# Sampling kernel on 8 cores: tap weights as 32x32 tiles in two column tiles and banks, with one PSUM bank shared in return

## The chip, the cores and the metric

One Trainium2 chip, all 8 cores of it. Each core runs the same program for one of the 4 images and for 64 of its 128 output channels, which lie on 128 partitions as two halves of the pixels; the sampling is done for the whole image on each of the two cores that share it. The metric is the device time in microseconds of the slowest core, taken as the median of several executions.

## The reference

The input is `x`, (4, 128, 128, 128). A first part (attention on the last 32x32 patch, gated by an F test) changes that patch alone. The second part is a bottleneck with a deformable convolution. Cut to what matters here:

```python
y  = relu(group_norm(conv1x1(x, w1)))              # 32 channels
off = conv3x3(y, w_off)                            # 18 channels: (dy, dx) for each of 9 taps
# for every pixel and tap k: sample y bilinearly at (row + ky + dy, col + kx + dx)
sampled = corner(y0, x0, wy0*wx0) + corner(y0, x0+1, wy0*wx1) + corner(y0+1, x0, wy1*wx0) + corner(y0+1, x0+1, wy1*wx1)
z  = einsum("bckhw,ock->bohw", sampled, w_def)     # 32 -> 32 channels, summed over 9 taps
out = relu(group_norm(conv1x1(z + y, w3)) + x)     # 128 channels
```

## The kernel before

The program has two phases in a row and a third that runs only if an offset is larger than one. Phase 1 reads `x`, makes the 32-channel `y` and its statistics, and does the patch. Phase 2 is the deformable convolution and the output, and it is where nearly all of the change lies.

**Chunks, sets, slots, steps.** Phase 2 works through the image in `CHUNKS` = 8 chunks of 16 rows. The pixels of a chunk lie as 4 column strips of 28 columns (the four quadrants of 32 partitions) and 16 edge columns, 512 columns in all. A chunk has 9 **slots**, one for each tap; three slots (one `ky`) are a **set**, so there are 24 sets. For each slot, TensorE spreads the offsets over the partitions by two bf16 matmuls (`offsets`, L1043 into bank `ps_d` and L1045 into bank `ps_y`), ScalarE turns them into `away`, `ydown` and `ady` (`distance` L956, `fall` L961 and L962), VectorE makes `hat` (L1117) and three weight planes (L1133, L1127, L1125), GpSimd makes `hatp` (L901). With those planes TensorE samples: `sample`, L1081, 32x32 matmuls in f32 (32 rows, 32 columns of the array) into the 4 banks of `ps_v`. A set is sampled in two **steps**: an even one with the pair of blocks (0, 1) and an odd one with the pair (2, 3), so that there are 48 steps. ScalarE copies a step's `ps_v` to `vs` (`keep`, L968).

**Tap weights.** `add_taps`, L1055, multiplies `vs` by the tap weights and sums over the taps in `ps_sum`. The weight `wbd` is block-diagonal, 128x128, with the 32x32 tap matrix four times on the diagonal (and once more turned by a quadrant, for the blocks whose samples lie turned). A step has 6 such matmuls, and each is two instructions in the records, since f32 takes two.

**The side bank.** A seventh bank, `ps_side`, takes three things in each chunk, one after the other: the 3x3 offset convolution of a later chunk (`fill("conv")`, L1027 and L1032), and the final 1x1 convolution of the finished chunk in two halves (`fill("h", 0)` and `fill("h", 1)`, L1036, h for short). ScalarE drains each: `x36` (L940) or four pieces and two edges of `h_all` (L947, L949). The tables `CONV_STEP`, `H_STEP` and `uses` say at which step each is issued.

**The order on TensorE** in a step n is: `offsets` of a slot, `add_taps(n - 2)`, the side use if there is one, in even steps `offsets` of a second slot, `sample(n)`. VectorE adds `ps_sum` and `y` into `sums` (`add_up`, L1149 and L1151) after slot 5 + 9(t + 1), counts statistics of `h_all` and takes the offsets' maximum. SyncE's queue (SPq) brings for each chunk the cut offsets (`place_cuts`, L849), the shifted rows for the convolution (`load_shifted`, L827), and the strips for the samples (`load_strips`, L838). In every engine the order is the order of the code, and an instruction that waits holds up all behind it.

## Time and profile before

| | us |
|---|---|
| median of 3 runs | 496.13 |
| the runs | 496.68, 491.8, 496.13 |
| the profiled execution | 493.98 |
| its slowest core, first to last instruction | 492.1 |
| all its cores | 481.8 to 492.1 |

The page describes the slowest core (core 3) of one execution. The profiled execution's own time is 1.9 us over that core's span, and 2.15 us under the median. Phase 1 takes the first 163 us of the span, the start of phase 2 (its first offsets have to be brought by DMA) to about 217 us, the even run of chunks from there to 453 us, and the last norm and the output the rest. A matmul's duration in a row is that of one from start to end with its passage through the array, so that matmuls overlap; the time that a piece of work takes is read from start to next start.

### The profile page before, as it was taken

The page shows a single profiled execution, that of the slowest core. Times are in us where ns is not written, and L with a number is a line of the kernel's source. Part 1 is how long each engine was busy: PE and PEld are TensorE (multiplying, and loading weights), DVE is VectorE, ACT ScalarE, POOL GpSimd, SP SyncE. Part 2 cuts the span into 40 slices and gives each one's busy share as a digit, 9 for nine tenths or more (in the row PEclk, how much of TensorE's full clock was granted, in tenths as well). Part 3 has the DMA queues.
Part 4 walks back from the last instruction along what each step waited for, and adds up shares of the span by engine and source line. Part 5 has one row for each costly group of instructions (what it writes and reads, how often), then busy time and mean ns, then how long its engine had stood idle before and what let it go on. Part 6 is the DMA issues. An engine that isn't in the chain of part 4 may idle for free.

```text
span 492.1 us, 18600 instructions; the slowest of 8 cores (481.8 to 492.1 us)
## 1 busy us (share of the span) xinstructions
PE 391.5 (80%) x8232; PEld 252.6 (51%) x8232; DVE 320.9 (65%) x588; ACT 229.5 (47%) x506; POOL 120.8 (25%) x128
## 2 busy tenths in 40 slices
PE   0756979989564527999899999999999999999300
PEld 0223435434222102668668777677687777778100
DVE  0224647575366628969869789788797897871281
ACT  1301303213111415556756857767567568572280
POOL 5000000410020003616235253263362542420000
PEclk9995967878585655889999999999999999999655
DMA  8996999999800383082620802605308021000055
GB/s 224 309 321 205 291 322 279 295 306 278 242 2 1 66 191 54 21 168 51 124 51 20 164 4 55 130 7 116 65 20 162 6 65 26 5 3 5 0 144 200
DMA packets 60917, 61.48 MB, mean 125 GB/s; under 512 B 34032, under 2 KB 49456, under 8 KB 60320
## 3 DMA queue, kind: packets, MB, share of 16 engines
q1 hardware_dynamic: 59792, 56.97, 44.9%
q0 software_dynamic: 464, 2.79, 1.9%
q8 instruction: 66, 1.08, 0.9%
q10 hardware_dynamic: 576, 0.48, 0.4%
q14 instruction: 19, 0.16, 0.1%
HBM read 51.33 MB, written 6.46 MB: 117 GB/s over the span
## 4 chain that ended last, share of the span: by engine, by line
PE 47%; DVE 5%; ACT 5%; SPq 3%; issue 3%; POOL 1%; DMA 1%; POOLq 0%; DVEq 0%; ACTq 0%
PE ps_v L1081 20%; PE ps_sum L1055 14%; PE ps_d L1043 3%; PE ps_side L1036 3%; PE ps_side L1027 3%; PE ps_y L1045 3%; DVE h_all L1217 2%; SPq L849 2%; ACT h_all L947 1%; SPq L855 1%; ACT away L956 1%; ACT ady L962 1%; ACT ydown L961 1%; DVE xres L1163 0%; DMA pxd<-cuts 0%
## 5 line engine op out<-in xcount | busy, mean ns | idle before, releaser
L1081 PE MATMUL ps_v<-planes,xT 32*32 32x252 f32 (+5 forms) x5376 | 125.0, 305 | 0.3 <-issue 0.3
L1081 PEld LDWEIGHTS ps_v<-planes,xT 32*32 32x32 f32 x5376 | 97.7, 105 | 34.6 <-issue 14.5
L901 POOL TENSOR_SCALAR hatp<-hat 128x512 f32<-128x512 f32 x72 | 67.8, 942 | 193.5 <-DVE hat L1117 187.0
L1055 PEld LDWEIGHTS ps_sum<-vs,wbd 128*128 128x128 f32 x576 | 78.6, 193 | 7.5 <-issue 1.6
L1055 PE MATMUL ps_sum<-vs,wbd 128*128 128x140 f32 (+2 forms) x576 | 78.7, 287 | 1.2 <-issue 1.2
L956 ACT ACTIVATE away<-ps_d 128x512 f32<-128x512 f32 x72 | 43.4, 603 | 69.1 <-PE ps_d L1043 68.9
L1117 DVE TENSOR_SCALAR hat<-away 128x512 f32<-128x512 f32 x72 | 41.5, 576 | 48.7 <-ACT away L956 48.7
L1133 DVE SCALAR_TENSOR_TENSOR planes<-ydown,hat 128x512 f32<-128x512 f32 x72 | 65.7, 913 | 0.8 <-ACT ady L962 0.6
L1127 DVE SCALAR_TENSOR_TENSOR planes<-ady,hat 128x512 f32<-128x512 f32 x72 | 55.3, 768 | 0.0
L1125 DVE SCALAR_TENSOR_TENSOR planes<-ydown,hatp 128x512 f32<-128x512 f32 x72 | 49.5, 688 | 0.5 <-POOL hatp L901 0.5
L407 PE MATMUL ps_y<-xr,w_in 128*32 128x480 f32 x256 | 44.5, 730 | 5.3 <-issue 3.8
L968 ACT ACTIVATE vs<-ps_v 128x504 f32<-128x504 f32 (+1 forms) x96 | 42.8, 514 | 7.1 <-PE ps_v L1081 7.1
L961 ACT ACTIVATE ydown<-ps_y 128x512 f32<-128x512 f32 x72 | 43.0, 597 | 4.1 <-DVE planes L1125 3.5
L962 ACT ACTIVATE ady<-ps_y 128x512 f32<-128x512 f32 x72 | 43.6, 605 | 0.0
L1043 PE MATMUL ps_d<-pxd,sel 128*128 128x512 bf16 x72 | 29.2, 406 | 12.5 <-DMA pxd<-cuts 11.4
L531 DVE BATCH_NORM_STATS2 y2stat<-ps_y 128x6 f32<-128x480 f32 x32 | 21.1, 660 | 25.8 <-PE ps_y L407 25.6
L1045 PE MATMUL ps_y<-pyd,sel 128*128 128x512 bf16 x72 | 28.9, 401 | 3.8 <-ACT ady L962 2.9
L426 PE MATMUL ps_k<-patch,proj 128*32 128x512 f32 x32 | 18.7, 717 | 15.4 <-DMA others<-in_patches 15.4
L947 ACT ACTIVATE h_all<-ps_side 64x224 f32<-64x224 f32 x64 | 22.5, 351 | 14.4 <-PE ps_side L1036 13.8
L342 ACT ACTIVATE xres<-ps_y 128x256 f32<-128x256 f32 x16 | 6.2, 384 | 48.6 <-PE ps_y L416 48.6
L1027 PE MATMUL ps_side<-shifted,w 96*32 96x448 f32 x192 | 25.1, 619 | 3.1 <-ACT shifted L976 3.1
L319 POOL COPY shifted<-xres 32x2286 f32<-32x2286 f32 (+1 forms) x3 | 6.3, 2086 | 86.2 <-ACT xres L342 86.0
(216 smaller groups left out, 448.9 us busy)
## 6 DMA issues: line engine op xcount, KB each, us to landing
xr<-in_x SPq DMA_DIRECT2D x16, 1920.0 KB, 13.7
shifted<-xd_padded SPq DMA_DIRECT2D x21, 320.0 KB, 5.3
xres<-in_xown SPq DMA_DIRECT2D x16, 256.0 KB, 4.2
out<-h_all SPq DMA_DIRECT2D x14, 256.0 KB, 4.1
xw<-xd_padded SPq DMA_DIRECT2D x28, 80.0 KB, 3.6
xd_padded<-xres SPq DMA_DIRECT2D x4, 520.0 KB, 7.3
others<-in_patches SPq DMA_DIRECT2D x1, 1536.0 KB, 13.7
h_all<-in_sel POOLq DMA_DIRECT2D x1, 1152.0 KB, 8.0
```

The source lines that it names most:

```text
L407: mm = nc.tensor.matmul(ps_y2[IMG[b], h, 0:UNIT], wf, xr[:, j, b, h * UNIT:(h + 1) * UNIT], start=True, stop=True)
L901: in_turn(nc.gpsimd.tensor_scalar(hatp[:, s % 2, :], hat[:, s % 2, :], -1.0, 1.0, ALU.mult, ALU.mult), hatp_ready, s + 1)
L956: nc.scalar.activation(away[:, s % 2, :], ps_d[:, :], ACT.Abs).then_inc(away_ready, 1)
L961: nc.scalar.activation(ydown[:, s % 2, :], ps_y[:, :], ACT.Copy)
L962: nc.scalar.activation(ady[:, s % 2, :], ps_y[:, :], ACT.Abs).then_inc(y_ready, 1)
L1043: nc.tensor.matmul(ps_d[:, :], sel2[:, 0, k, :], pxd[:, t % 2, :], start=True, stop=True).then_inc(d_filled, 1)
L1045: nc.tensor.matmul(ps_y[:, :], sel2[:, 1, k, :], pyd[:, t % 2, :], start=True, stop=True).then_inc(y_filled, 1)
L1055: mm = nc.tensor.matmul(ps_sum[:, SUM_AT[g]:SUM_AT[g + 1]], wbd[:, TURN[g], K * ky + kx, :], vs[:, V_AT[g] + kx * WIDTHS[g]:V_AT[g] + (kx ...
L1081: mm = nc.tensor.matmul(out[IC * quad:IC * quad + IC], xT[part, t % 2, at + r * WINDOW:at + (r + 1) * WINDOW], moving, start=(r == i0 + ky ...
L1125: nc.vector.scalar_tensor_tensor(target, ydown[:, s % 2, :], 0.0, hatp[:, s % 2, :], ALU.max, ALU.mult).then_inc(planes_ready, 1)
L1127: nc.vector.scalar_tensor_tensor(target, ady[:, s % 2, :], -1.0, hat[:, s % 2, :], ALU.add, ALU.mult)
L1133: nc.vector.scalar_tensor_tensor(target, ydown[:, s % 2, :], 0.0, hat[:, s % 2, :], ALU.min, ALU.mult)
```

## The change

The tap weights become one 32x32 matrix for each tap, `wtap`, instead of the block-diagonal `wbd`. A set's samples, once all four blocks are copied, are multiplied by 24 matmuls of 32x32: 3 (`kx`) times 4 row tiles times 2 classes of columns. Class 0 is columns 0 to 231 (edge columns and block 0), whose samples lie on their own quadrant and go to bank 0 of `ps_sum`; class 1 is columns 232 to 511, turned by a quadrant, and goes to bank 1. Since `ps_sum` now has two banks, the side bank goes: `ps_side` is `ps_y`, and the three side uses of a chunk share it with the offsets. So a side use waits until ScalarE has read the last offsets from it (`y_ready`), and the next offsets' matmul into `ps_y` waits until ScalarE has drained the side use (`side_drained`). `vs` has two buffers. `add_taps(u)` now takes a whole set, in even steps only, behind the first slot's offsets and ahead of the second's, two steps later than before. Side uses stand in odd steps only: the convolution three steps earlier, the two h one and two steps later. `add_up` follows a slot later and in three operations instead of two; `count` moves from slot 0 to slot 5. SyncE requests the shifted rows ahead of the cut offsets. `wtap` has 144 KB where `wbd` had 1152 KB.

```diff
-TURN = (0, 1, 0, 1)
+TURN = (0, 1, 1, 0)
+COLUMNS_AT = (64, 232, 372, 0)
+REGULAR_AT = GROUP * EDGE
+CLASSES = ((0, 232, 0), (232, BANK, 1))
...
-CONV_STEP = lambda t: max(0, 2 * K * (t - 1) - 2)
-H_STEP = 2 * K + 2
+CONV_STEP = lambda t: max(0, 2 * K * (t - 1) - 5)
+H_STEP = 2 * K + 3
...
-ADD_AT = TAPS + 5
+ADD_AT = TAPS + 6
+COUNT_AT = 5
...
-        vs = sb("vs", [C, K * BANK])
+        vs = sb("vs", [C, 2, K, BANK])
...
-        ps_sum = ctx.enter_context(nc.psum_tensor("ps_sum", [C, BANK], F32))
+        ps_sum = ctx.enter_context(nc.psum_tensor("ps_sum", [C, len(CLASSES), BANK], F32))
...
-        ps_side = ctx.enter_context(nc.psum_tensor("ps_side", [C, BANK], F32))
+        ps_side = ps_y
...
                 for t in range(LAST):
+                    if t + 2 <= LAST:
+                        load_shifted(t + 2)
                     place_cuts(t + 1)
                     if t + 2 <= LAST:
-                        load_shifted(t + 2)
                         load_strips(t + 2)
...
                 def keep(n):
                     act.wait_ge(v_filled, n + 1)
-                    at_least(act, taps_added, n - 1)
+                    at_least(act, taps_added, n // 2 - 1)
...
+                placed = {"y": 0, "side": 0}
+
                 def fill(use):
                     (kind, n), t = use
                     at_least(pe, side_drained, NUMBER[use] - 1)
+                    at_least(pe, y_ready, placed["y"])
+                    placed["side"] = NUMBER[use]
...
                     at_least(pe, y_ready, s)
+                    at_least(pe, side_drained, placed["side"])
+                    placed["y"] = s + 1
                     nc.tensor.matmul(ps_y[:, :], sel2[:, 1, k, :], pyd[:, t % 2, :], start=True, stop=True).then_inc(y_filled, 1)
 
-                def add_taps(n):
-                    u, pair = divmod(n, 2)
+                def add_taps(u):
                     t, ky = divmod(u, K)
-                    pe.wait_ge(v_kept, n + 1)
-                    if ky == 0 and pair == 0:
+                    pe.wait_ge(v_kept, 2 * u + 2)
+                    if ky == 0:
                         at_least(pe, sums_ready, t)
-                    for g in PAIRS[pair]:
-                        for kx in range(K):
-                            mm = nc.tensor.matmul(ps_sum[:, SUM_AT[g]:SUM_AT[g + 1]], wbd[:, TURN[g], K * ky + kx, :],
-                                                  vs[:, V_AT[g] + kx * WIDTHS[g]:V_AT[g] + (kx + 1) * WIDTHS[g]],
-                                                  start=(ky == 0 and kx == 0 and g == 0), stop=False, skip_group_check=True)
+                    for kx in range(K):
+                        for r in range(4):
+                            for c, (lo, hi, turn) in enumerate(CLASSES):
+                                part, quad = slice(IC * r, IC * r + IC), (r - turn) % 4
+                                mm = nc.tensor.matmul(ps_sum[IC * quad:IC * quad + IC, c, lo:hi], wtap[part, K * ky + kx, :], vs[part, u % 2, kx, lo:hi],
+                                                      start=(ky == 0 and kx == 0), stop=False, skip_group_check=True)
                     mm.then_inc(taps_added, 1)
...
-                    if n >= 2:
-                        add_taps(n - 2)
+                    if n % 2 == 0 and n >= 4:
+                        add_taps((n - 4) // 2)
...
-                add_taps(STEPS - 2)
-                add_taps(STEPS - 1)
+                add_taps(SETS - 2)
+                add_taps(SETS - 1)
```

Where the instructions stand. TensorE, an odd step with h in the kernel before (ps_d and ps_y are the offsets, ps_sum the taps, ps_side the h, ps_v the sample):

```order
L1043 MATMUL ps_d<-pxd,sel 128x512 [waits away_ready,px_loaded]
L1045 MATMUL ps_y<-pyd,sel 128x512 [waits y_ready2]
L1055 MATMUL ps_sum<-vs,wbd 128x140 [waits v_kept]
L1055 MATMUL ps_sum<-vs,wbd 128x140 x2
L1055 MATMUL ps_sum<-vs,wbd 128x64 x3
L1036 MATMUL ps_side<-sums,w3r 128x512 [waits sums_ready2,side_drained]
L1081 MATMUL ps_v<-planes,xT 32x3x28 [waits v_kept,turned,planes_ready]
```

The same odd step in the changed kernel:

```order
L1051 MATMUL ps_d<-pxd,sel 128x512 [waits away_ready,px_loaded]
L1055 MATMUL ps_y<-pyd,sel 128x512 [waits side_drained,y_ready2]
L1044 MATMUL ps_y<-sums,w3r 128x512 [waits sums_ready2,y_ready2,side_drained]
L1091 MATMUL ps_v<-planes,xT 32x3x28 [waits v_kept,turned,planes_ready]
L1091 MATMUL ps_v<-planes,xT 32x3x28 x3
```

The taps have left the odd step, and the h follows directly on the offsets whose bank it takes. TensorE, the even step behind it in the changed kernel, with the taps of a set (the pair 232, 280 comes 12 times):

```order
L1051 MATMUL ps_d<-pxd,sel 128x512 [waits away_ready,px_loaded]
L1055 MATMUL ps_y<-pyd,sel 128x512 [waits side_drained,y_ready2]
L1066 MATMUL ps_sum<-vs,wtap 32x232 [waits v_kept]
L1066 MATMUL ps_sum<-vs,wtap 32x280
...
L1051 MATMUL ps_d<-pxd,sel 128x512 [waits away_ready,px_loaded]
L1055 MATMUL ps_y<-pyd,sel 128x512 [waits side_drained,y_ready2]
L1091 MATMUL ps_v<-planes,xT 32x3x28 [waits v_kept,turned,planes_ready]
```

In place of 6 matmuls of 128x128 in each step there are 24 of 32x32 in every second one, between the two slots' offsets. ScalarE in an odd step with h of the changed kernel (away, ydown and ady read the offsets, vs is the copy of the samples, h_all the drain of the side use):

```order
L959 ACTIVATE away<-ps_d 128x512 [waits hat_ready2,d_filled]
L964 ACTIVATE ydown<-ps_y 128x512 [waits planes_ready,y_filled]
L965 ACTIVATE ady<-ps_y 128x512
L971 ACTIVATE vs<-ps_v 128x3x168 [waits taps_added,v_filled]
L971 ACTIVATE vs<-ps_v 128x3x140
L950 ACTIVATE h_all<-ps_y 64x8x28 [waits side_filled]
```

The order on ScalarE is the same as before; what has changed is that `ady` of this step is what the h on TensorE waits for, and the last piece of h_all what the next offsets into ps_y wait for.

## Rows read from the trace of the kernel before

**Rows 1.** The page: span, and TensorE's granted clock in 40 slices.
```profile
span 492.1 us, 18600 instructions; the slowest of 8 cores (481.8 to 492.1 us)
...
PEclk9995967878585655889999999999999999999655
```

**Rows 2.** The page: chain that ended last, by line.
```profile
PE ps_v L1081 20%; PE ps_sum L1055 14%; PE ps_d L1043 3%; PE ps_side L1036 3%; PE ps_side L1027 3%; PE ps_y L1045 3%; DVE h_all L1217 2%; SPq L849 2%; ACT h_all L947 1%; SPq L855 1%; ACT away L956 1%; ACT ady L962 1%; ACT ydown L961 1%; DVE xres L1163 0%; DMA pxd<-cuts 0%
```

**Rows 3.** One chunk's stretch of TensorE: length, PE busy, granted clock.
```profile
285.46:318.49 33.03, 32.88 (x822) 1.00 0.36 70
```

**Rows 4.** Timeline of TensorE: start, length, instruction.
```profile
309.69 0.39 PE L1043 MATMUL ps_d<-pxd,sel 128*128 128x512 bf16 x1
310.23 0.39 PE L1045 MATMUL ps_y<-pyd,sel 128*128 128x512 bf16 x1
...
311.78 1.08 PE L1036 MATMUL ps_side<-sums,w3r 128*128 128x512 f32 x2
312.79 2.34 PE L1081 MATMUL ps_v<-planes,xT 32*32 32x84 f32 x104
...
320.13 0.38 PE L1045 MATMUL ps_y<-pyd,sel 128*128 128x512 bf16 x1
320.44 2.76 PE L1081 MATMUL ps_v<-planes,xT 32*32 32x84 f32 x120
323.13 0.39 PE L1043 MATMUL ps_d<-pxd,sel 128*128 128x512 bf16 x1
323.36 0.38 PE L1045 MATMUL ps_y<-pyd,sel 128*128 128x512 bf16 x1
323.57 1.49 PE L1055 MATMUL ps_sum<-vs,wbd 128*128 128x140 f32 x12
325.00 2.34 PE L1081 MATMUL ps_v<-planes,xT 32*32 32x84 f32 x104
327.27 0.39 PE L1043 MATMUL ps_d<-pxd,sel 128*128 128x512 bf16 x1
...
327.71 1.73 PE L1055 MATMUL ps_sum<-vs,wbd 128*128 128x168 f32 x12
329.28 0.38 PE L1043 MATMUL ps_d<-pxd,sel 128*128 128x512 bf16 x1
```

**Rows 5.** Timeline of ScalarE in the same chunks.
```profile
306.67 0.71 ACT L947 ACTIVATE h_all<-ps_side 64x224 f32<-64x224 f32 x2 [0.43 <-PE ps_side L1036]
...
308.60 0.60 ACT L956 ACTIVATE away<-ps_d 128x512 f32<-128x512 f32 x1
...
309.57 0.61 ACT L962 ACTIVATE ady<-ps_y 128x512 f32<-128x512 f32 x1
...
328.66 0.60 ACT L962 ACTIVATE ady<-ps_y 128x512 f32<-128x512 f32 x1
```

**Rows 6.** A stretch: busy PE, PEld, DVE, ACT, POOL; then VectorE's hat, 250 to 450.
```profile
306.00:339.00 33.00, 32.85 (x815) 24.66 (x814) 27.84 (x43) 22.62 (x54) 13.37 (x14) 1.00 0.37 73
...
L1117 DVE TENSOR_SCALAR hat<-away 128x512 f32<-128x512 f32 x53 | 31.3, 591 | 32.8 <-ACT away L956 32.8
```

**Rows 7.** Start of phase 2: TensorE and ScalarE; the page's row of a DMA.
```profile
190.12 1.72 PE L1027 MATMUL ps_side<-shifted,w 96*32 96x448 f32 x8
...
209.36 0.44 PE L1043 MATMUL ps_d<-pxd,sel 128*128 128x512 bf16 x1 [0.74 <-DMA pyd<-cuts]
...
191.49 0.59 ACT L962 ACTIVATE ady<-ps_y 128x512 f32<-128x512 f32 x1
...
shifted<-xd_padded SPq DMA_DIRECT2D x21, 320.0 KB, 5.3
```

**Rows 8.** Stretches of the whole core: busy PE, PEld, DVE, ACT, POOL; clock; DMA.
```profile
130.00:132.00 2.00, 0.01 (x3) 0.01 (x3) 0.00 (x0) 0.00 (x0) 0.00 (x0) 0.50 0.89 339
...
190.00:217.00 27.00, 26.20 (x549) 17.09 (x552) 23.03 (x33) 14.33 (x30) 11.43 (x12) 0.78 0.33 60
```

**Rows 9.** The tile ps_sum: weight loads of the taps, min/median/max ns.
```profile
L1055 PEld LDWEIGHTS ps_sum<-vs,wbd x576: 186/191/224, 202.3 to 455.7; 128*128 128x128 f32 x192
```

More of the change, by code:

```diff
@@ L204, in phase1 @@
         wts = sb("wts", [B * IC, B * PATCH])
-        wbd, sel2, w36, pxd, pyd, shifted, xw = first
+        wtap, sel2, w36, pxd, pyd, shifted, xw = first
         sizes = np.cumsum([0, 2 * TAPS * C, BANK, PADROWS * PW, PPIX, PPIX, PPIX]).tolist()
@@ L742, in phase2 @@
         sem = lambda n: ctx.enter_context(nc.semaphore(n))
-        wbd, sel2, w36, pxd, pyd, shifted, xw = first
+        wtap, sel2, w36, pxd, pyd, shifted, xw = first
         w3, same, g3, b3, last_loaded = last
@@ L1554, in layout @@
     w36[..., 0:2 * TAPS] = woff.transpose(4, 2, 3, 1, 0).reshape(K, IC, K, 2 * TAPS)
-    wbd = np.zeros((4, IC, 2, TAPS, 4, IC), np.float32)
-    for q in range(4):
-        for n in range(2):
-            wbd[(q + n) % 4, :, n, :, q] = i["L1_conv_w_def"].reshape(IC, IC, TAPS).transpose(1, 2, 0)
+    wtap = np.tile(i["L1_conv_w_def"].reshape(IC, IC, TAPS).transpose(1, 2, 0), (4, 1, 1))
     quarters = np.arange(PIX).reshape(QUARTERS, QROWS // STEP_ROWS, STEP_ROWS, W)
```

37 lines of the change are left out of this document (20 added, 17 removed).

## The prediction

> **What bounds the kernel now.** I read the page's slices first, then the chain, then one chunk instruction by instruction. The slices [rows 1] show the granted clock at its full level, 2.4 GHz, from the 19th slice to the 37th, where phase 2 runs evenly. The chain [rows 2] is made of TensorE's lines: the samples 20% of the span, the taps 14% (some 69 us), offsets and side uses 3% each. A chunk takes 33.03 us, of which TensorE is busy 32.88 [rows 3]. So in phase 2 a microsecond off TensorE's own sequence is a microsecond off the time, and one added to it costs one, as long as nobody else is next. VectorE is next: in a stretch of 33.00 us, one chunk with its transpose, sums, counts and maximum, it is busy 27.84 us [rows 6], so 5 us are free there. Its idle time of 32.8 us in 200 us, ahead of hat, waits for ScalarE's away and so for TensorE's offsets [rows 6]. ScalarE is lighter still, 22.62 of 33.00.
>
> **The taps, 24 sets.** Before, the taps of an even step last from 327.71 to 329.28, 1.57 us, those of an odd step from 323.57 to 325.00, 1.43 us [rows 4]: 3.00 us a set. They stream 3 x 512 columns. An f32 column costs 4 cycles: the h, 512 columns, is followed by the sample after 312.79 - 311.78 = 1.01 us [rows 4], and 512 x 4 / 2.4 GHz is 0.85. So 2.56 us would do, and the narrow ones are held up by weight loads of 191 ns [rows 9]. After, eight tiles (4 row tiles, each with 2 column tiles) can work at once if they do as in the samples. There, in an even step, 120 instructions take 323.13 - 320.44 = 2.69 us [rows 4]. The widest tile of that step streams 18 pieces of 84 columns, 1512 x 4 / 2.4 GHz = 2.52 us, so that both column tiles do run together (apart they would stream 2772 columns, 4.62 us) and the overhead is 0.17 us. For the taps the wider class rules: 3 x 280 x 4 / 2.4 = 1.40 us, and the same overhead gives 1.57. Entering tile mode costs 0.09 more than staying out of it: ps_y to sample 320.44 - 320.13 = 0.31 us, ps_y to taps 323.57 - 323.36 = 0.21 [rows 4]. So 1.66 us a set, and 24 x (3.00 - 1.66) = **-32.2 us**. The ends: 1.40 with no overhead, another -6 us, and 2.56 with the column tiles one after the other. I take 1.66, as the samples are the nearest row and use the same eight tiles.
>
> The Trainium skill (TensorEngine Tiling (Array Packing), Key Properties) says that a change of tiling mode drains TensorE, and this change makes two more of them in each even step. By that rule, the trace agrees: going in costs 0.09 us [rows 4], and were it free, the sum would be 24 x 0.09 = 2 us lower.
>
> **The shared bank, the term against it.** In an odd step, the side use now stands right behind the offsets into the same bank, and waits for their ady; behind it on TensorE is the sample, which needs nothing from it, and behind that everything else. How long: in the kernel before, offsets' ps_d starts at 327.27 [rows 4], and their ady ends at 328.66 + 0.60 = 329.26 [rows 5]: 1.99 us. TensorE resumes 0.05 us after an ady: 309.57 + 0.61 = 310.18 [rows 5] against ps_y at 310.23 [rows 4]. So the side use starts 2.04 us after its ps_d, where two offsets alone take 323.57 - 323.13 = 0.44 us [rows 4]: a stall of 1.60 us. ScalarE is free when it begins, so no less and little more; at the upper end a weight load of 0.19 [rows 9] comes after the wait, 1.8 us. The side uses that meet it in the even run are the convolutions of steps 7 to 31 (5) and the h of steps 9 to 41 (12); at steps 45 and 47 no offsets are left, and the last h come after all steps. 17 x 1.60 = **+27.2 us**. In the even step the first offsets are followed by 1.66 us of taps, so that the second ps_y comes 0.44 + 1.66 + 0.22 = 2.3 us after the first ps_d and finds its bank read (2.04): no stall. If the taps were shorter than 1.4 us, it would take up the difference. The way back costs nothing: ScalarE, having copied a step's samples meanwhile, drains an h in 308.60 - 306.67 = 1.93 us [rows 5], 1.01 + 1.93 = 2.9 us after the h started, and the next ps_y comes only behind h, sample and ps_d, 1.01 + 2.27 + 0.22 = 3.5 us.
>
> **What goes.** In each of 7 chunks the ps_y of the step after the first h waited for ScalarE's drain: 310.23 - 309.69 = 0.54 us instead of 0.22 [rows 4]. ScalarE now has that work in another step: 7 x 0.32 = **-2.2 us**.
>
> **The start of phase 2.** The first convolution there started at 190.12 right behind its ps_y, and would now start after ady, 191.49 + 0.59 + 0.05 = 192.1 [rows 7]: +2.0. The next one now stands in step 1 and pays about 1.8: its shifted rows, requested when the first is filled (3 issues, then 5.3 us to landing [rows 7]), land about when its ady is done. In step 2 no taps stand between the two slots' offsets, so the second ps_y waits 2.04 - 0.66 = 1.4. Against them, the wait of 0.74 for the cut offsets [rows 7] is covered, -0.7. And this stretch runs at a mean clock of 0.78 [rows 8]; the taps of three of its steps (4.4 us at full clock, 5.6 there) move behind it, where the clock is full: -1.2, of which I take -0.9. Sum **+3.6 us**.
>
> **Phase 1.** At 130 to 132 us TensorE does nothing and the DMA engines are full [rows 8], the last x and the tables at once. 1008 KB less of tables at 339 GB/s are 3.0 us at most. If the two queues share evenly, x ends no earlier, since tables enough remain. Between 0 and -3.0 I take **-0.7**, nearer the end where it is hidden. Other edits have one answer, nothing: vs in strided pieces copies as many elements; three adds in place of two, a slot later, and the count in slot 5 lie in VectorE's 5 us; the h at step 6t + 9 needs a sum that VectorE makes about 3 us into step 6t + 8, over 4 us before. If VectorE lagged by a slot there, that slot (27.84 / 9, 3.1 us) would still end within the 4.
>
> **Sum.** -32.2 + 27.2 - 2.2 + 3.6 - 0.7 = -4.3 us. On the profiled execution, 493.98 - 4.3 = 489.7; that execution lies 2.15 under the median, so against 496.13 the forecast is **491.8 us**. Most of what the taps give is handed back by the bank.
>
> **Rivals.** *Serial column tiles (the change does not do what it says).* In the samples four matmuls of other row tiles stand between two of the same; in the taps the two column tiles of a row follow each other directly. If the second has to wait for the first, the taps stream 512 columns and not 280: 2.56 + 0.26 = 2.8 us a set, 24 x 1.16 = 28 us more, +24 against before, 520 us. For it: no row shows that adjacency. Against it: 120 instructions start in 2.69 us [rows 4], and in any group of sixteen a row tile recurs. The Trainium skill (TensorE: Matmul & The Clock Gate, Part 3, The mechanism) says that a weight load overlaps a running matmul only where the row group differs, which speaks for this rival; the samples' rows speak against the strict form of it.
>
> *The clock falls in the stalls.* TensorE is idle for 1.6 us in the middle of an odd step, 17 times; if the sample behind it then runs at 1.2 GHz, it takes 2.27 us more: up to 17 x 2.27 = 39 us, +34 against before, 530 us, and it decides the sign from 4.3 / 17 = 0.25 us a stall. For it: at the start of phase 2 the clock is at 0.78 on average though TensorE is busy 26.2 of 27 us [rows 8]. Against it: in the even run it stays at 1.00 [rows 3], and the stalls leave TensorE busy for 85% and more.
>
> *More gain.* Phase 1 gives the full 3.0 (-2.3 more) and the taps come to 1.45 in place of 1.66 (-5): -11 to -12 us, 484 us. For it: the samples' overhead of 0.17 may belong to their four narrow rounds, which the taps have not. Against it: no row shows the two parts of that overhead.
>
> **Chances.** The forecast with the errors of its terms (the stall 1.4 to 1.8, the taps 1.5 to 1.8 a set, hence about 5 us either way) 0.76, the larger gain 0.10, serial column tiles 0.06, the clock 0.08. About 1%, 5 us, is what a measurement can tell here from no change. Of the forecast's 0.76 some 0.29 lie beyond 5 us gained, 0.41 within, 0.06 beyond 5 us lost. So faster 0.39, within 1% 0.41, slower 0.20. The range takes the forecast's errors, most of the larger gain and the smaller part of the clock's case: 481 to 502.
>
> **What would show it.** In the profile after: taps of a set from start to next start near 1.6 us (2.6 or more: serial); in odd steps a gap of 1.6 us on TensorE between ps_y and the side use, put down to ady; none ahead of the offsets in even steps; a chunk of 33.03 - 3 x 1.34 + 3 x 1.60 - 0.32 = 33.5 us, hardly other than before; clock 1.00 there; the last twelve steps shorter than before, since only two of them hold a stall, which is where the gain comes from. The forecast is wrong if the gap is far from 1.6, or if the even steps show a new one.

## The result, and the profile after

The changed kernel took **526.78 us** (median of 10, 522.29 to 531.49), the kernel before 494.94 us beside it (median of 10, 491.8 to 496.82): a ratio of 1.063, 95% interval [1.059, 1.068]. The prediction said 491.8 us with a range of 481 to 502. It was wrong, by 35 us and in sign. In the profiled executions of both kernels on this first chip the cores of one die are over 1% slower than those of the other; the control on a second chip (e4_control) is without that and has the same gaps.

The page after, answering to [rows 1, 2]: the span, the slices of the granted clock, one code queue, the chain by line.

```profile
span 522.7 us, 19762 instructions; the slowest of 8 cores (508.7 to 522.7 us)
...
PEclk9987868887756556989979989989989999999855
...
q8 instruction: 70, 1.15, 0.9%
...
PE 35%; issue 11%; SPq 5%; ACT 5%; DVE 4%; another core or an unknown queue 3%; DMA 3%; ACTq 1%; DVEq 0%
PE ps_v L1091 15%; PE ps_sum L1066 6%; SPq L851 5%; PE ps_y L1035 5%; PE ps_y L1044 4%; PE ps_y L1055 4%; DVE h_all L1231 2%; ACT h_all L950 1%; ACTq L990 1%; DMA shifted<-xd_padded 1%; DMA pyd<-cuts 1%; ACT ydown L964 1%; ACT ady L965 1%; PE ps_y L1040 1%
```

The taps did leave the chain (14% before, 6% now). What came is "issue", 11%: TensorE idle while no semaphore holds it. And the clock, an unbroken row of nines in phase 2 before, now has a hole every third slice or so. The next view shows one of them. It is the timeline of TensorE (start, length, instruction, idle time before it), answering to [rows 4].

```profile
296.10 2.34 PE L1091 MATMUL ps_v<-planes,xT 32*32 32x84 f32 x104
...
301.22 2.62 PE L1091 MATMUL ps_v<-planes,xT 32*32 32x84 f32 x108
307.68 0.36 PE L1091 MATMUL ps_v<-planes,xT 32*32 32x84 f32 x12 [3.84 <-issue]
308.20 0.38 PE L1055 MATMUL ps_y<-pyd,sel 128*128 128x512 bf16 x1 [0.16 <-issue]
310.08 2.05 PE L1044 MATMUL ps_y<-sums,w3r 128*128 128x512 f32 x2 [1.50 <-issue]
312.05 4.03 PE L1091 MATMUL ps_v<-planes,xT 32*32 32x84 f32 x104
...
321.58 0.38 PE L1055 MATMUL ps_y<-pyd,sel 128*128 128x512 bf16 x1 [0.16 <-DMA pyd<-cuts]
323.45 0.96 PE L1035 MATMUL ps_y<-shifted,w 96*32 96x448 f32 x8 [1.50 <-issue]
...
328.68 0.38 PE L1055 MATMUL ps_y<-pyd,sel 128*128 128x512 bf16 x1 [0.16 <-issue]
328.99 1.64 PE L1066 MATMUL ps_sum<-vs,wtap 32*32 32x232 f32 x48
330.79 0.38 PE L1055 MATMUL ps_y<-pyd,sel 128*128 128x512 bf16 x1 [0.16 <-issue]
```

Three things are to be seen. The taps of a set take 1.64 us and the side uses stand 1.50 us idle behind the offsets, both as forecast. But inside an even sample, between its 108th and 109th matmul, TensorE stands still for 3.84 us. And after that gap and the side use's own 1.50 us the h takes 2.05 us instead of 1.10 and the odd sample 4.03 instead of 2.34: the clock is at its lower level, 1.2 GHz. The chunk from the conv at 282.64 to that at 323.45 is 40.81 us, against 33.03 [rows 3]: 34.0 without gap and slow clock, 3.84 of gap, 0.95 + 1.69 of slow clock, and 0.3 of smaller pieces. On the eight cores together a core has 5.5 such gaps in phase 2, 15.2 us in all, and 29 us at 1.2 GHz (means of the cores); before it had one of 0.9 us and no slow stretch.

What TensorE lacks in the gap is seen in the windows (length, PE busy, PEld, DVE, ACT, POOL, clock, DMA share, GB/s): two gaps with the stretches ahead of them, then the chunk, and the stretches that answer to [rows 6, 8].

```profile
259.50:264.30 4.80, 4.10 (x141) 2.36 (x128) 4.36 (x8) 2.80 (x7) 2.38 (x3) 1.00 1.18 208
264.30:267.00 2.70, 0.01 (x2) 0.00 (x0) 0.97 (x1) 0.00 (x0) 1.90 (x2) 1.00 0.12 23
...
290.70:300.00 9.30, 7.49 (x251) 4.84 (x244) 7.49 (x14) 6.56 (x17) 1.86 (x2) 1.00 0.61 107
300.00:305.00 5.00, 3.68 (x129) 2.21 (x125) 4.99 (x7) 2.59 (x6) 3.23 (x4) 1.00 1.14 205
305.00:307.70 2.70, 0.02 (x4) 0.02 (x4) 0.04 (x1) 0.00 (x0) 1.05 (x1) 1.00 0.01 2
...
282.64:323.45 40.81, 31.06 (x877) 19.04 (x887) 26.18 (x44) 22.63 (x53) 13.38 (x14) 0.92 0.32 57
...
306.00:339.00 33.00, 25.73 (x715) 15.95 (x726) 20.58 (x35) 18.85 (x44) 9.16 (x10) 0.90 0.19 31
190.00:217.00 27.00, 21.97 (x445) 11.56 (x450) 15.53 (x22) 9.21 (x19) 8.94 (x9) 0.68 0.44 78
```

From 300 to 305 the DMA engines are full (share 1.14), and TensorE resumes 2.7 us after they are empty. TensorE's own code comes over them too, on queue q8, in packets of 16384 bytes. The trace's records of these packets give starts at 291.00, 297.34, 304.92 and 311.16: the third begins just as the engines become free, 1.1 us into the gap, takes 1.31 us, and TensorE goes on 1.45 us after its end. The Trainium skill (Advanced Engine Details and Errata, ISA Cache) says that a line of the instruction cache is 16 KB, 256 instructions, and that there are only two lines; for TensorE it also gives 128 KB, which would be eight. The trace agrees with the size, and with no more than one packet fetched ahead, as the counts below show.

What filled the engines is SyncE, in the order that the change gave it (its DMA issues, same core):

```profile
290.76 5.69 SPq L840 DMA_DIRECT2D xw<-xd_padded  x8
296.49 1.18 SPq L870 DMA_DIRECT2D xres<-in_xown  x2
297.72 2.13 SPq L829 DMA_DIRECT2D shifted<-xd_padded  x3
313.31 3.35 SPq L851 DMA_DIRECT2D pxd<-cuts  x4
```

Strips, residual rows and next shifted rows go out in a row, and by the page's row of their DMA the last now land after 6.6 us, 5.3 before [rows 7]:

```profile
shifted<-xd_padded SPq DMA_DIRECT2D x21, 320.0 KB, 6.6
```

The request of the rows was moved ahead of the cuts, and so to directly behind the strips of the loop's last turn.

That a gap is tied to code and not to an operation is seen in its place. On core 1, whose trace has 8808 matmuls and as many weight loads, the gaps of four chunks end at records 6757, 8521, 10285 and 12049, each 1764 behind the last. The h behind them stands at 6777, 8549, 10321 and 12093, 1772 apart, as the program has it. So the gap moves 8 instructions ahead from chunk to chunk, with a grid of its own. With TensorE's semaphore instructions counted too, the grid is exact: the four gaps end at instructions 6843, 8635, 10427 and 12219, 1792 apart, which is 7 times 256. In all sixteen traces of this case, from 214 us on and on every core whose record is complete, each of the 276 code gaps of over 0.6 us ends at a place that leaves 187 when divided by 256. I call these places the borders of the packets. Seven packets are nearly one chunk of the program, and the same border falls into the same transfers in chunk after chunk.

The borders also show how late a packet is. From one border to the next nearly always one packet starts, and it is the one that is needed at the next border. In the changed kernel, from 236 to 400 us, the 24 packets that ended a gap started 2.8 to 5.4 us after TensorE had passed the border before, with a DMA share of 1.0 to 1.2 in the microsecond ahead of them. Of the 123 others (the packets just behind a gap left out) half started within 0.75 us of their border and four in five within 1.1.

The start of phase 2, answering to [rows 7], is also as forecast in its kinds, though longer: the conv waits for ady, the second one for its rows.

```profile
187.71 0.61 PE L1055 MATMUL ps_y<-pyd,sel 128*128 128x512 bf16 x1 [1.34 <-ACT ady L965]
190.31 1.72 PE L1035 MATMUL ps_y<-shifted,w 96*32 96x448 f32 x8 [1.99 <-issue]
...
203.23 1.72 PE L1035 MATMUL ps_y<-shifted,w 96*32 96x448 f32 x8 [2.49 <-DMA shifted<-xd_padded]
...
213.78 0.44 PE L1055 MATMUL ps_y<-pyd,sel 128*128 128x512 bf16 x1 [0.47 <-ACT ady L965]
```

ScalarE's ady, for which a side use waits, is as long as it was [rows 5]:

```profile
309.37 0.60 ACT L965 ACTIVATE ady<-ps_y 128x512 f32<-128x512 f32 x1
```

And a weight load of the taps (tile ps_sum, min/median/max ns) is 105 ns where it was 191 [rows 9]:

```profile
L1066 PEld LDWEIGHTS ps_sum<-vs,wtap x1152: 101/105/108, 221.5 to 487.4; 32*32 32x32 f32 x192
```

### The profile page after: what moved, and what is told of

The parts are those of the page before. It is cut to its first block, busy times and chain, and to the rows that moved or that the text cites. A ratio compares the mean times of both kernels' runs of the same rounds, so it can differ in the third digit from the quotient of the medians.

```text
span 522.7 us, 19762 instructions; the slowest of 8 cores (508.7 to 522.7 us)
## 1 busy us (share of the span) xinstructions
PE 364.6 (70%) x8741; PEld 205.0 (39%) x8808; DVE 310.6 (59%) x596; ACT 229.4 (44%) x506; POOL 120.2 (23%) x128
## 4 chain that ended last, share of the span: by engine, by line
PE 35%; issue 11%; SPq 5%; ACT 5%; DVE 4%; another core or an unknown queue 3%; DMA 3%; ACTq 1%; DVEq 0%
PE ps_v L1091 15%; PE ps_sum L1066 6%; SPq L851 5%; PE ps_y L1035 5%; PE ps_y L1044 4%; PE ps_y L1055 4%; DVE h_all L1231 2%; ACT h_all L950 1%; ACTq L990 1%; DMA shifted<-xd_padded 1%; DMA pyd<-cuts 1%; ACT ydown L964 1%; ACT ady L965 1%; PE ps_y L1040 1%
## 5 line engine op out<-in xcount | busy, mean ns | idle before, releaser
L1091 PE MATMUL ps_v<-planes,xT 32*32 32x252 f32 (+5 forms) x5376 | 132.3, 314 | 14.3 <-issue 14.2
L1091 PEld LDWEIGHTS ps_v<-planes,xT 32*32 32x32 f32 x5376 | 100.6, 108 | 62.5 <-issue 38.9
L1127 DVE TENSOR_SCALAR hat<-away 128x512 f32<-128x512 f32 x72 | 32.5, 451 | 90.1 <-ACT away L959 89.0
L1066 PE MATMUL ps_sum<-vs,wtap 32*32 32x280 f32 (+1 forms) x1152 | 42.6, 381 | 4.2 <-issue 4.1
L1035 PE MATMUL ps_y<-shifted,w 96*32 96x448 f32 x192 | 27.7, 671 | 15.1 <-issue 9.5
L1044 PE MATMUL ps_y<-sums,w3r 128*128 128x512 f32 x32 | 21.4, 757 | 20.9 <-issue 17.9
L1066 PEld LDWEIGHTS ps_sum<-vs,wtap 32*32 32x32 f32 x1152 | 26.1, 104 | 17.3 <-issue 14.3
L950 ACT ACTIVATE h_all<-ps_y 64x224 f32<-64x224 f32 x64 | 22.5, 351 | 13.9 <-PE ps_y L1044 13.3
## 6 DMA issues: line engine op xcount, KB each, us to landing
xr<-in_x SPq DMA_DIRECT2D x16, 1920.0 KB, 14.2
```

The costliest lines, as they stand in the source:

```text
L1035: mm = nc.tensor.matmul(bank[WINDOW * q:WINDOW * q + WINDOW, 0:MAIN], w36[:, ky, :], shifted[:, HALO - 1 + ky:HALO - 1 + ky + ROWS, STRIDE ...
L1066: mm = nc.tensor.matmul(ps_sum[IC * quad:IC * quad + IC, c, lo:hi], wtap[part, K * ky + kx, :], vs[part, u % 2, kx, lo:hi], start=(ky == 0 ...
L1091: mm = nc.tensor.matmul(out[IC * quad:IC * quad + IC], xT[part, t % 2, at + r * WINDOW:at + (r + 1) * WINDOW], moving, start=(r == i0 + ky ...
```

## The experiments

The theories: **A**, once a chunk a packet of TensorE's code stands behind SyncE's burst, and the gap with the handoff stall behind it brings the clock down. **B**, the gap belongs to a place in TensorE's code, whatever the transfers do. **C**, my prediction's rival: the handoff stalls of 1.5 us alone bring the clock down. Later **D**: the stream is simply denser than code can be fetched. Fourteen kernels ran; every ratio is to the kernel before on the same chip (486 to 488 us there), with its 95% interval. "Code gaps" are TensorE's idle times over 0.6 us ahead of or inside samples and taps, "slow" the time at 1.2 GHz, both from 214 us to near the last sample, in us a core, mean of the eight.

| kernel | time, us | ratio | code gaps | slow |
|---|---|---|---|---|
| before (its own trace) | | | 0.9 | 0 |
| changed (first chip) | 526.78 | 1.063 [1.059, 1.068] | 15.2 | 28.6 |
| e4_control | 516.47 | 1.059 [1.055, 1.063] | 14.2 | 23.0 |
| e1_spread | 493.87 | 1.015 [1.011, 1.018] | 0.9 | 3.5 |
| e2_norows | 492.06 | 1.010 [1.007, 1.013] | 1.0 | 1.6 |
| e3_align | 495.70 | 1.018 [1.013, 1.022] | 4.1 | 2.6 |
| e5_order | 555.06 | 1.143 [1.136, 1.149] | 0.2 | 54.3 |
| e6_taps128 | 513.08 | 1.054 [1.051, 1.057] | 1.7 | 1.7 |
| e7_cover | 483.18 | 0.993 [0.991, 0.996] | 3.9 | 5.2 |
| e8_cover_burst | 482.36 | 0.990 [0.987, 0.992] | 7.2 | 4.2 |
| e9_pd | 484.65 | 0.991 [0.987, 0.995] | 3.4 | 3.1 |
| e10_xres | 505.59 | 1.038 [1.030, 1.047] | 4.8 | 6.4 |
| e11_before_order | 490.69 | 1.010 [1.008, 1.012] | 2.1 | 0 |
| e12_pd_cover | 491.70 | 1.011 [1.008, 1.014] | 10.9 | 17.7 |
| e13_cover_align | 478.31 | 0.976 [0.969, 0.983] | 5.1 | 1.2 |
| e14_cover_order | 491.61 | 1.005 [1.001, 1.009] | 7.8 | 15.4 |

**e1_spread.** The same requests, spread out; `(xres of the turn)` stands for the lines that request the residual rows.

```diff
+                load_shifted(2)
                 for t in range(LAST):
-                    if t + 2 <= LAST:
-                        load_shifted(t + 2)
                     place_cuts(t + 1)
+                    (xres of the turn)
+                    if t + 3 <= LAST:
+                        load_shifted(t + 3)
                     if t + 2 <= LAST:
                         load_strips(t + 2)
-                    (xres of the turn)
```

> The changed kernel with SyncE's requests spread out: shifted rows two chunks ahead right after their buffer is free and before the strips, the residual rows after the cuts, so that strips, residual and shifted rows no longer go out in a row. Theory A (a fetch of TensorE's code stands behind that burst once a chunk; the gap of 2.3 to 3.8 us and the handoff stall behind it bring the clock down): gaps of the middle of the even sample gone, clock 1.00 through the chunks, 497 to 505 us. Theory B (the gap belongs to a place in TensorE's code, whatever the transfers do): gaps at the same place, 522 to 529 us. Theory C (the handoff stalls of 1.5 us alone bring the clock down): gaps gone but the clock still falls to 0.5 for 6.8 us a chunk, 510 to 518 us.

Ratio 1.015. The windows of a chunk, of the even run, and of the stretch behind its strips:

```profile
303.83:337.80 33.97, 28.05 (x881) 18.29 (x894) 27.09 (x44) 22.59 (x53) 13.44 (x14) 1.00 0.36 68
261.40:459.40 198.00, 167.08 (x5305) 110.24 (x5338) 149.28 (x246) 129.69 (x302) 67.88 (x67) 1.00 0.25 48
...
312.00:317.00 5.00, 3.35 (x99) 2.08 (x87) 5.00 (x9) 3.35 (x7) 1.20 (x2) 1.00 0.61 95
...
258.00:261.40 3.40, 3.40 (x74) 1.73 (x76) 2.18 (x3) 1.96 (x7) 3.04 (x3) 0.50 0.02 5
```

The DMA engines are no longer full, the gaps are gone, and the clock holds for 198 us although three stalls of 1.50 us a chunk are all still there. As the cause of the loss C falls by this. It is not empty, though. Just ahead of these 198 us, behind an h's stall that ended at 257.54, the same core ran at 1.2 GHz for 3.4 us (last row), and three more cores did so once, with no code gap of over 0.6 us near it. That is four times in some 140 such stalls, at about 1.3 us each (3.4 x 2.64 / 6.8), where the changed kernel is at 1.2 GHz for 3.4 to 10 us in most chunks. A chunk is 33.97 us, in place of 40.81.

**e2_norows.** The shifted rows of the third chunk on are not loaded (the convs work on old rows).

> The changed kernel without the loads of shifted rows from the third chunk on (the conv of those chunks works on old rows), so that SyncE's burst is shorter by its last three transfers and TensorE waits for them no longer. Theory A: the gaps and clock falls vanish or shrink to under 1 us, 495 to 505 us. Theory B: gaps of 2.3 to 3.8 us at the same place in the code, 520 to 529 us. Theory C: as in e1_spread, 510 to 518 us.

Ratio 1.010, chunks of 33.9 us in most cores. It says as e1_spread does that the burst is needed for the gaps.

**e3_align.** Transfers as in the change; only the code is shifted, by 128 instructions.

```diff
+                for n in range(64):
+                    nc.tensor.matmul(ps_d[:, 0:2], sel2[:, 0, 0, :], sel2[:, 0, 0, 0:2], start=True, stop=True)
                 for s in range(AHEAD):
```

> The changed kernel with 64 two-column matmuls into the offsets' bank (128 instructions with their weight loads, 8192 bytes of code, half a packet of a fetch) ahead of the first sample, a cost of 3 to 8 us once. The program after them is the same, but the borders of the code packets lie half a packet elsewhere in it. Theory A: a fetch is asked for at other times; gaps move or vanish, 500 to 535 us, and what gaps there are follow the burst. Theory B: the gaps stand half a packet (128 instructions) away from the middle of the even sample or are gone. Theory C: as far as gaps vanish, the clock falls all the same. If neither the gap's place nor its length changes, code is not its cause.

Ratio 1.018, with 64 idle matmuls more. The DMA engines are as full as in the changed kernel, and TensorE works on (the 5 us behind SyncE's requests on core 1, and the chunk behind them):

```profile
284.00:289.00 5.00, 4.96 (x153) 2.77 (x151) 3.85 (x7) 3.69 (x8) 1.66 (x2) 1.00 1.12 210
...
302.60:337.35 34.75, 29.67 (x890) 18.06 (x894) 26.49 (x44) 22.56 (x53) 13.38 (x14) 1.00 0.36 67
```

So the burst alone does not make the gap either: it needs a border of the packets near it. On core 1 the packets that start in the burst come 1.6 to 2.4 us behind their border, where the four of the changed kernel's core 1 came 3.7 to 4.3 us behind. What stays in the even run are gaps of 0.6 to 1.4 us in some chunks of some cores, and these leave the clock up. At 214 to 221 us, ahead of the even run, seven cores still have one of 1.9 to 3.5 us, and on six of them the clock falls behind it.

**e4_control.** The changed kernel unedited.

> The changed kernel once more, nothing edited, beside the kernel before on this chip: the ratio of 1.063 and the gaps of the even sample with the clock falls behind them should be back (ratio 1.055 to 1.07), or the experiments on other chips can't be held against it. If the gaps are a matter of the chip, it comes out near 1.015 to 1.02 as e1_spread and e3_align did.

Ratio 1.059 and 14.2 us of code gaps: the loss is the kernel's, not the first chip's.

**e5_order.** SyncE's order as before: cuts, shifted rows, strips, residual rows.

> The changed kernel with SyncE's order undone: cuts, then shifted rows, strips and residual rows, as before. The shifted rows are then asked for only behind the cuts, some 3 us ahead of the conv that reads them. Theory A: the burst comes at another part of the code, gaps of 2.3 to 3.8 us gone or moved; if gone, a conv waits 2 to 4 us for its rows in six chunks, ratio 1.03 to 1.06. Theory B (a place of the code): gaps stay at the middle of the even sample and the rows' wait comes on top, ratio 1.08 to 1.11.

Ratio 1.143, beyond every forecast. The gaps of the even sample are gone (0.2 us), as A has it, but each conv waits 8.5 us for its rows, where I had 2 to 4:

```profile
332.32 0.38 PE L1054 MATMUL ps_y<-pyd,sel 128*128 128x512 bf16 x1
341.24 1.72 PE L1034 MATMUL ps_y<-shifted,w 96*32 96x448 f32 x8 [8.54 <-DMA shifted<-xd_padded]
```

SyncE issues the rows only behind the cuts, which are made later than I had assumed:

```profile
327.83 3.34 SPq L851 DMA_DIRECT2D pxd<-cuts  x4
331.21 3.20 SPq L851 DMA_DIRECT2D pyd<-cuts  x4
334.46 1.56 SPq L829 DMA_DIRECT2D shifted<-xd_padded  x3
```

The clock is then down for 10 to 14 us a chunk, 54 us a core. With the conv where the change puts it, the early request is therefore necessary; its place right behind the strips is not.

**e6_taps128.** The 24 small taps of a set as 6 block matmuls (one block matrix serves both rotations, so a part of the sums goes to the wrong quarter).

> The changed kernel with the taps made by 128x128 block matmuls again (6 a set instead of 24 tiles), all else as changed; one block matrix serves both rotations, so a part of the sums goes to the wrong quarter. It undoes the dense tap code and 18 x 2 x 2 instructions a set. By the rows of before a set of taps is 3.00 us instead of 1.64: 24 x 1.36 = +33 us on TensorE. Theory B (dense code): gaps gone, clock 1.00, so 526.8 - 30 + 33 = 525 to 535 us. Theory A: gaps only where a border still meets the burst, 530 to 560 us. Theory C: clock falls stay, 545 to 560 us.

Ratio 1.054, chunk 36.6 us, no code gaps, clock up. Against e1_spread the tiles are worth 36.6 - 34.0 = 2.6 us a chunk, 0.9 a set. The taps have 2.59 us from start to next start (312.43 to 315.02), not the 3.00 of before, since they are 6 wide ones and not 24 narrow ones. I had counted them at 3.00: brought to the first chip by its ratio the time is 1.054 x 494.94 = 521.6 us, 3 to 13 us under what B gave and farther under A and C. That the gaps are gone fits A, whose borders lie elsewhere in the shorter code, and as well a stream that is merely less dense (D).

**e7_cover.** e1_spread with the samples cut in two, so that each handoff of the bank lies behind work; the taps also move ahead of the first offsets.

```diff
                 for n in range(STEPS):
-                    for s in taps_at(n)[:1]: offsets(s)
                     if n % 2 == 0 and n >= 4:
                         add_taps((n - 4) // 2)
+                    for s in taps_at(n)[:1]: offsets(s)
+                    sample(n, 0)
                     for use in uses(n):
                         fill(use)
                     for s in taps_at(n)[1:]: offsets(s)
-                    sample(n)
+                    sample(n, 1)
```

> The kernel of e1_spread with each sample cut in two: taps, offsets, first part of the even sample, offsets, the rest, offsets, most of the odd sample, the side use (conv or h), the rest. Each handoff of the shared bank, 1.5 us three times a chunk in e1_spread, then lies behind a piece of a sample. If those stalls are the rest of the loss, a chunk falls from 34.0 us to 29.5 to 30.5 us: 486.98 x 1.0145 = 494 less some 6.5 x 4 = 26 us, so a ratio of 0.95 to 0.97 to the kernel before. If VectorE (27.8 us busy a chunk) or ScalarE then sets the pace, 31 to 33 us a chunk and 0.975 to 1.0. If the shorter pieces starve TensorE of code again, above 1.0.

**e8_cover_burst.** e7_cover with the changed kernel's order of requests.

> The kernel of e7_cover with the changed kernel's own order of SyncE's requests (strips, residual and shifted rows in a row). Theory A: a fetch of code meets the burst again where a packet's border lies in it, as each chunk's code is nearly seven packets long: gaps of 2 to 4 us in several chunks, and without the handoff stalls near them the clock may stay up; 8 to 30 us above e7_cover. Theory B: as e7_cover within 1%.

Ratios 0.993 and 0.990: the stalls go, and both are faster than the kernel before, by 1% at most. For e7 I had expected 0.95 to 0.97 if the stalls were the rest of the loss; that is missed. TensorE's idle time ahead of the side uses falls from 25.5 to 2.3 us a core, but the stretch from the first conv to the last sample only by 15 us (means of the cores), and its chunks take 31.3 us and more, not 29.5 to 30.5. Code gaps take back 3 us; the rest I have not assigned. My expectation of e8 under A was 8 to 30 us too high. It has more gaps than e7 (7.2 us against 3.9), and it is no slower than e7: most are 1 to 2 us with no stall behind them. A burst in the program is not yet a burst at a border. In e8_cover_burst a chunk of 31.5 us has TensorE idle for nothing but 0.16 us ahead of each offsets, a 0.57 and one code gap of 0.82.

**e9_pd.** e1_spread with the side bank shared with ps_d; samples whole.

```diff
-        ps_side = ps_y
+        ps_side = ps_d
...
-                    at_least(pe, y_ready, placed["y"])
+                    at_least(pe, away_ready, placed["d"])
```

> The kernel of e1_spread with the side bank shared with ps_d in place of ps_y, samples whole. A side use then follows one read of ScalarE (the distances, 0.5 us) instead of three (1.45 us), so that each handoff of 1.50 us should be 0.4 to 0.7 us: 3 x 0.8 to 1.1 = 2.4 to 3.3 us less a chunk (34.0 to about 31.3 us), if the h drain (1.9 us) behind the kept samples is done before the next distances; else up to 1 us comes back in front of them, three times a chunk. Against e1_spread's 1.0145 to before: 0.97 to 0.985, or 1.00 to 1.01 if the drain takes the stall's place.

Ratio 0.991. The handoff is 0.52 us in place of 1.50, as expected, and the drain gives a little back in front of the next distances:

```profile
312.64 1.10 PE L1045 MATMUL ps_d<-sums,w3r 128*128 128x512 f32 x2 [0.52 <-issue]
...
316.31 0.38 PE L1054 MATMUL ps_d<-pxd,sel 128*128 128x512 bf16 x1 [0.31 <-ACT h_all L953]
```

The window of a chunk of core 0 that has no gap:

```profile
296.40:328.90 32.50, 28.62 (x880) 18.51 (x890) 27.64 (x44) 22.33 (x53) 13.40 (x13) 1.00 0.40 71
```

It is 32.5 us, 1.5 less than e1_spread's, about half of the 2.4 to 3.3 that I had expected, and the ratio lies in neither of the two ranges I had given.

**e10_xres.** The changed kernel with the residual rows alone moved, to behind the cuts: the burst is 1.2 us shorter and ends earlier.

> The changed kernel with only the residual rows moved in SyncE's order, to behind the cuts, so that the shifted rows follow the strips directly and the burst ends 1.2 us earlier in the code. Theory A, as the fetches of the changed kernel have it (a code packet asked for within 1 us of the burst's last transfer starts 4 to 5 us late; one asked for earlier or later starts within 1.3 us): a packet is still late where its border falls next to the burst's end, gaps of 1 to 3 us in some chunks, ratio 1.02 to 1.06. If the residual rows themselves were the cost, gaps gone as in e1_spread, 1.01 to 1.02. Theory B: no change from 1.059.

Ratio 1.038, between control and spread. The gap is at the same place in the code, ahead of the same last 12 matmuls of an even sample, and is 1.4 us at most and often none, where it was 1.3 to 4.1:

```profile
290.83 2.62 PE L1091 MATMUL ps_v<-planes,xT 32*32 32x84 f32 x108
294.21 0.36 PE L1091 MATMUL ps_v<-planes,xT 32*32 32x84 f32 x12 [0.76 <-issue]
```

The border stays, the burst ends earlier, the gap shrinks with it: neither B nor the residual rows by themselves. But the small gaps are not free: on seven cores the clock fell in the even run, for 3.4 us at a time, behind one of 0.5 to 1.1 us with the handoff stall after it.

**e11_before_order.** The kernel before with the new order of requests alone.

> The kernel before with only one part of the change: SyncE asks for the next shifted rows ahead of the cuts, hence right behind strips and residual rows. Theory A: of itself the new order makes the burst, but the code of a chunk of this kernel is not a whole number of packets and its taps are half as dense, so a packet's border meets the burst in one chunk or two at most: ratio 0.995 to 1.015, TensorE gaps over 1 us not more than two a core. If the order alone is the cost, as the even-sample gaps in most chunks of the changed kernel would then say: 1.03 to 1.05.

Ratio 1.010: A's range. A core has 2.1 us of code gaps instead of 0.9, and the clock falls behind none. In that kernel a border comes back to the burst in one or two chunks. So the order costs 4.5 us of itself, of which the gaps are 1.2 and the rest is not assigned, and 20 and more only with the new code and stalls.

**e12_pd_cover.** e9_pd with each odd sample cut behind its first 4 of 13 rows of tiles for the side use, which ScalarE drains ahead of the kept samples.

> The kernel of e9_pd with each odd sample that has a side use cut behind its first 4 of 13 rows of tiles, the use made there, and ScalarE draining the use ahead of the samples it keeps. That covers the 0.52 us handoff and the 0.31 us wait of the next distances behind an h, at 0.1 us for the change of tiles: 0.5 to 0.7 us less a side use, 1.5 to 2.1 us a chunk (32.5 to about 30.7), so 10 to 14 us less than e9_pd, ratio 0.965 to 0.975 to before. If ScalarE's later keep holds up the next even sample, no gain: 0.985 to 0.995. If code packets come late again where the code is now denser, above 0.99.

Ratio 1.011, a miss: I expected 0.965 to 0.975. The waits that it was to cover are covered, but the code gaps are back, in most cores 2 to 4 us in each of four chunks, as here ahead of the last 9 matmuls of that first piece (timeline of core 7):

```profile
312.78 0.63 PE L1094 MATMUL ps_v<-planes,xT 32*32 32x84 f32 x23
316.55 0.55 PE L1094 MATMUL ps_v<-planes,xT 32*32 32x168 f32 x9 [3.14 <-issue]
```

SyncE's issues ahead of it:

```profile
307.00 1.66 SPq L829 DMA_DIRECT2D shifted<-xd_padded  x3
310.03 7.59 SPq L840 DMA_DIRECT2D xw<-xd_padded  x8
```

And the window around its start, with a DMA share of 1.24:

```profile
311.00:315.00 4.00, 2.41 (x89) 1.35 (x67) 4.00 (x8) 1.59 (x4) 1.11 (x2) 1.00 1.24 213
```

The shorter chunk has brought rows and strips together again. That left a choice between A and D, and the two last kernels each move one side of it.

**e13_cover_align.** e12_pd_cover with the 64 idle matmuls of e3_align (into ps_y).

> The kernel of e12_pd_cover with 64 two-column matmuls (128 instructions, half a code packet) ahead of the first offsets, so that the borders of the packets lie elsewhere in the same program; some 4 us once. Theory A (border meets burst): the gaps of 2.9 to 3.2 us and the clock falls behind them go or shrink to under 1.5 us, a chunk of 30.7 to 31.5 us for 34 to 36, ratio 0.96 to 0.985 to before. Theory D (density: the stream is faster than code can be fetched): gaps of the same length elsewhere, ratio 1.00 to 1.02.

**e14_cover_order.** e12_pd_cover with the changed kernel's order of requests.

> The kernel of e12_pd_cover with SyncE's order of the changed kernel (strips, residual and shifted rows in a row, a little after the place where e12_pd_cover has shifted rows and strips). The borders stay. Theory A: the late packet is another one; by how the burst now falls the gaps can be gone (0.965 to 0.985) or stand at another place in the program (1.00 to 1.03), not at the one of e12_pd_cover. Theory D: gaps at the same place, 1.01 to 1.02.

e13_cover_align: ratio 0.976 [0.969, 0.983], the fastest of all. Its gaps are 0.6 to 2.0 us, the slow clock 1.2 us a core, most chunks 31 to 32.5 us. e14_cover_order: ratio 1.005, with gaps of 3.9 to 4.5 us in some chunks and none in others of the same program. Here the windows of two neighbouring chunks of core 3, and of the stretch ahead of the gap in the first:

```profile
306.00:343.70 37.70, 33.36 (x890) 19.28 (x887) 26.22 (x44) 22.73 (x53) 13.38 (x13) 0.91 0.33 61
343.70:374.80 31.10, 30.35 (x892) 18.38 (x890) 26.63 (x43) 22.61 (x53) 13.40 (x13) 1.00 0.38 71
...
322.00:327.00 5.00, 4.22 (x152) 2.76 (x136) 4.84 (x8) 3.21 (x8) 2.60 (x3) 1.00 1.13 222
```

The gap itself, 2 matmuls ahead of an even sample's end:

```profile
330.21 0.43 PE L1093 MATMUL ps_v<-planes,xT 32*32 32x84 f32 x2 [3.98 <-issue]
```

The DMA engines are full ahead of it, as in the changed kernel; its code packet starts at 327.40. Its gaps end at records 8543 and 10313, those of e12 at 8037, 9807 and 11577: 1770 apart in both, and 8543 - 8037 = 506 between the kernels, two packets. It is the same grid, hit at another border. D would have left e13_cover_align as slow as e12_pd_cover and the gaps of e14_cover_order at e12's places, and it cannot explain a chunk of 31.1 us of the same code next to one of 37.7. The time of e14_cover_order alone, 1.005 to 1.011, would not have told them apart.

## Why the prediction was wrong

Its own steps, one after the other.

**What bounds the kernel.** Right. TensorE's sequence sets the time; VectorE, busy 27 us of a chunk in every kernel here, never became the bound, down to chunks of 31 us.

**The taps, -32.2 us.** Right in size: 1.64 us a set for a forecast of 1.66, the column tiles at once. The rival of serial column tiles (2.8 us) is out.

**The shared bank, +27.2 us.** Right in kind and nearly in size. TensorE is idle for 1.50 us and the side use starts 2.11 us after its ps_d (e3_align: 289.70 to 291.81), for a forecast of 2.04, so each stall costs 1.67 and not 1.60. The even steps have none, as forecast. An undisturbed chunk is 34.0 us against 33.5: 0.2 of the difference are the three longer stalls, some 0.1 a set I have not assigned.

**What goes, -2.2 us, and the start of phase 2, +3.6.** The wait behind the first h is gone. At the start the second conv waited 2.49 us, for its rows and not for ady, where I had 1.8, and the clock there was 0.68 and not 0.78 (rows above); chunks 2 and 3 take up to 5 us more than the later ones on some cores even in e1_spread. Together with the chunks that makes e1_spread's +7 us for a sum of -4.3. The traces part these 11 us. From the first conv to the last sample e1_spread takes 294.8 us and the kernel before 287.7 (means of the cores, on different chips). Up to the sixth step it is 5.9 us longer, for a forecast of 3.6 and the chunk's 0.5; in the next thirty steps 7.2 us, for a forecast of 2.3; in the last twelve 6.1 us shorter, where the sum needed about 10.

**"Other edits have one answer, nothing".** This is the step that failed. The sentence lists the edits of VectorE and ScalarE and leaves out SyncE's new order and what 1162 more instructions mean for the fetching of code; both were in the diff. The request of the rows joined strips and residual rows into one burst, and a border of TensorE's code packets fell right behind it in most chunks. That is 15 us of gaps a core. It was most of the changed kernel's surprise, with the slow clock behind it: without the burst (e1_spread, e2_norows) or with the border elsewhere (e3_align) 4 to 5% of the 6% are gone.

**The rival of the clock, 0.08.** It named nearly the right time (530 us), but by a wrong condition, so that this is luck. It had each stall of 1.6 us pull the clock down; in e1_spread three stand in each chunk, and the clock falls behind four of some 140. What pulls it down in the changed kernel is a code gap of 2.3 us or more with a handoff 0.8 us later (in e10_xres 0.5 to 1.1 us was enough on seven cores), and in e5_order one long wait (8.5 us). Its price, 0.95 us for an h and 1.69 for an odd sample, is right in kind; in the chunk shown 2.64 us are lost in a stretch of 6.8 at 1.2 GHz. Of the 28.6 us that a core spends so, 28.6 x 2.64 / 6.8 = 11 us are loss. Gaps 15, clock 11 and e1_spread's 7 are 33 us, or 31 without the gaps and the slow clock that e1_spread has itself; measured were 526.78 - 494.94 = 31.8 (the three terms come from different executions).

**More gain, 484 us.** Out in this kernel. With the bank's handoff covered or shorter e7_cover, e8_cover_burst and e9_pd come to 0.99; only e13_cover_align reaches 484 / 496 = 0.976.

What stays open: that a packet waits behind the burst rests on how long after its border it starts, on its start at the moment when the engines come free (304.92), on the grid, and on kernels that move one or the other. Which of the 16 engines carries it, and when exactly TensorE asks, no record says. After a gap the next packet also starts late (311.16, 3.5 us behind the border at which TensorE resumed), though the engines are then empty. In the 21 such cases of the changed kernel it starts 1.0 to 1.6 us after the side use that ends the handoff stall, so it may wait for the same stall; no run tests that.

## What to carry to other kernels

A moved DMA request is never free by itself: ask what it now stands next to, and who else uses the engines at that moment, the fetching of code included. Where an engine shows "issue" gaps at places that drift slowly against the program, compare their spacing in instructions with that of the code packets (here 256 instructions, some 253 records without the semaphore instructions), and look at the DMA share ahead of them; a few idle instructions are the cheapest test. A bank shared between two uses wants work that needs neither behind the first: cutting the samples made 1.06 into 0.99 (e8_cover_burst). The bank shared with ps_d, fewer cuts, spread requests and shifted code came to 0.976 (e13_cover_align).

## What the runs showed of the hardware

TensorE runs out of code for up to 4.5 us when a 16384-byte packet comes due while the DMA engines are full for some 5 us (share 1.1 or more). Such a packet starts 2.8 to 5.4 us after the border before in the changed kernel, others mostly within 1.1 us. A packet itself takes 0.9 to 1.5 us there, and such a gap ends 1.3 to 1.5 us after it. All 276 code gaps end at one place in 256 of TensorE's instructions. 64 idle matmuls ahead of a loop changed the time by 4% (e3_align) and 3.5% (e13_cover_align).

The granted clock mostly bore three stalls of 1.50 us in 34 us at 1.00, but fell behind such a stall four times in some 140 (e1_spread). With a code gap ahead of the stall there is no sharp limit in these runs: it stayed up after 1.1 to 1.4 us in e3_align (the stall 2 us behind it), fell after some of 0.5 to 1.1 us in e10_xres, and after all of 2.3 to 4.1 us in the changed kernel. In e7_cover it fell once in a single gap of 2.56 us.
